# Running sums' addends in PSUM, normalization on the scalar engine, carries on the x halves and src loaded first, in a two-layer graph kernel

**Profiler page.** How to read it: one execution, slowest core, us unless ns; L and a number is a source line. 1 busy time by engine, 2 the same in 40 slices (tenths; PEclk the granted TensorE clock), 3 DMA queues, 4 the chain that set the end, 5 groups by cost and what they waited for, 6 DMA issues and landing times.

```text
span 1277.7 us, 10304 instructions
## 1 busy us (share of the span) xinstructions
PE 532.3 (42%) x2732; PEld 448.6 (35%) x2732; DVE 842.2 (66%) x1914; ACT 336.7 (26%) x1192; POOL 957.3 (75%) x994
## 2 busy tenths in 40 slices
PE   0699999999911110004433344444312322130000
PEld 0387878787710100004333344444312222130000
DVE  7889999999978887038888899866442524520000
ACT  2535555555123332002222222222120211200000
POOL 6777677777777777677777777777777777777767
PEclk9999999999965555555555555555555555555555
DMA  5999998110000001225665655521202102010000
GB/s 171 228 242 238 229 250 229 35 36 13 14 13 13 13 13 28 83 50 182 204 204 174 205 197 179 169 81 51 55 18 56 50 20 55 15 42 11 11 11 12
DMA packets 149475, 124.63 MB, mean 98 GB/s; under 512 B 119828, under 2 KB 130773, under 8 KB 143204
## 3 DMA queue, kind: packets, MB, share of 16 engines
q1 hardware_dynamic: 115828, 88.01, 23.4%
q0 software_dynamic: 31568, 22.28, 8.9%
q10 hardware_dynamic: 2016, 13.65, 2.7%
HBM read 65.36 MB, written 62.08 MB: 100 GB/s over the span
## 4 chain that ended last, share of the span: by engine, by line
POOL 45%; issue 15%; DMA 0%; POOLq 0%
POOL arena L674 29%; POOL out_dram L682 15%; POOL halves L655 1%; DMA halves<-carry,idx_carry 0%; POOLq L153 0%; POOL end_state L700 0%; POOL out_dram L704 0%; POOLq L679 0%; POOLq L692 0%; POOLq L686 0%
## 5 line engine op out<-in xcount | busy, mean ns | idle before, releaser
L603 POOL DMA_INDIRECT rows<-in_x_dram,idx_src x196 | 196.9, 1005 | 66.6 <-issue 62.6
L655 POOL DMA_INDIRECT halves<-rows,idx_dst x196 | 194.2, 991 | 61.2 <-issue 60.8
L682 POOL DMA_INDIRECT out_dram<-rows,idx_out x196 | 190.8, 973 | 62.4 <-issue 62.4
L674 POOL DMA_INDIRECT arena<-halves,idx_src x196 | 185.3, 946 | 64.6 <-issue 62.9
L674 POOL DMA_INDIRECT arena<-halves,idx_dst_s x196 | 184.9, 944 | 59.7 <-issue 59.7
L913 PE MATMUL psM<-w2p,arena 65*128 65x384 f32 x392 | 170.7, 522 | 34.0 <-ACT arena L757 17.8
L924 PEld LDWEIGHTS psR<-prods,ident 128*128 128x128 f32 x896 | 125.0, 197 | 38.6 <-DVE prods L1239 4.5
L1446 DVE TENSOR_REDUCE arena<-arena 128x896 f32<-128x1792 f32 x14 | 28.5, 2032 | 159.8 <-DMA arena<-halves,idx_dst_s 159.8
L1004 PE MATMUL psR<-ident,hd 128*128 128x128 f32 x112 | 30.9, 432 | 227.2 <-DVE hd L1503 227.2
L924 PE MATMUL psR<-prods,ident 128*128 128x112 f32 x896 | 123.8, 278 | 0.6 <-DVE prods L1239 0.6
L1004 PEld LDWEIGHTS psR<-ident,hd 128*128 128x128 f32 x112 | 22.7, 240 | 228.7 <-DVE hd L1503 228.7
(11 more groups left out here) (227 smaller groups left out, 1412.3 us busy)
## 6 DMA issues: line engine op xcount, KB each, us to landing
halves<-paired SPq DMA_DIRECT2D x24, 1024.0 KB, 7.0
paired<-halves SPq DMA_DIRECT2D x24, 1024.0 KB, 7.7
states<-hd ACTq DMA_DIRECT2D x14, 952.0 KB, 3.9
paired<-in_x_dram SPq DMA_DIRECT2D x24, 512.0 KB
out_dram<-prods SPq DMA_DIRECT2D x24, 512.0 KB, 3.1
arena<-dist_row SPq DMA_DIRECT2D x14, 448.0 KB, 6.5
rows<-in_x_dram,idx_src POOLq DMA_INDIRECT x196
halves<-in_x_dram SPq DMA_DIRECT2D x1, 3136.0 KB, 14.5
```

What stands on the lines that cost most here:

```text
L603: pool.indirect_dma_start(x_src[:, c], None, x, bass.IndirectOffsetOnAxis(ap=idx_src[:, c:c + 1], axis=0)).then_inc(landed, DMA)
L655: pool.indirect_dma_start(halves1, bass.IndirectOffsetOnAxis(ap=idx_dst[:, c:c + 1], axis=0), rows[:, c], None).then_inc(rows_out[n % 2], DMA)
L674: pool.indirect_dma_start(lring[:, b, k * GROUP + t], None, nodes1, bass.IndirectOffsetOnAxis(ap=idx[:, c:c + 1], axis=0)).then_inc(l_in[b ...
L682: pool.indirect_dma_start(out, bass.IndirectOffsetOnAxis(ap=idx_out[:, c:c + 1], axis=0), rows[:, c], None, bounds_check=bound, oob_is_err ...
```

**Starting point.**

| what | value |
|---|---|
| time, median of 3 runs | 1283.34 us (1280.85 to 1284.94) |
| the profiled execution's own time | 1279.49 us |
| its span in the trace | 1277.7 us |
| busy: PE, PEld, DVE, ACT, POOL | 532.3, 448.6, 842.2, 336.7, 957.3 us |
| five groups of 196 indirect DMAs on POOL, busy | 196.9 + 194.2 + 190.8 + 185.3 + 184.9 = 952.1 us |
| idle time between those, put down to issue | 62.6 + 60.8 + 62.4 + 62.9 + 59.7 = 308.4 us |

**Reference program.**

```python
edge_index = jnp.stack([src, dst])
h = jnp.maximum(_layernorm(x, axis=-1), 0.0)
# per edge: a small network of the edge's weight makes 384 radial factors, combined
# with spherical harmonics of edge_attr_3 and h[src]; summed into out[dst]
x = x + _L0_gnn_ref(h, edge_weight, edge_attr_3, edge_index, w1, b1, w2, b2)
h = jnp.maximum(_layernorm(x, axis=-1), 0.0)
# four heads; per edge a logit of both ends, softmax over the edges of one src,
# weighted sum of the rows at dst into out[src]
x = x + _L1_gnn_ref(h, edge_index, w, fc_w, fc_b, bias)
```

**Change tried.**

- The three loads of `src` are issued first on SyncE, as soon as `src_i` is filled, on a semaphore of their own; the constants `ident` and `flip` are loaded from ScalarE's queue. The first 14 gathers of x take their row numbers from `src_i` itself and wait for these loads only. The row of ones in `hidden` is written by ScalarE instead of VectorE.
- From chunk 1 on, centering and scaling of a chunk are no longer two VectorE operations over the chunk: ScalarE squares and rectifies each column of 32 features with a bias and a scale, 14 activations for the second; VectorE makes only the small bias and scale tables.
- The addends of the running sums lie in one PSUM bank, single, instead of two buffers in SBUF. `upper` shrinks from four slots to two, so VectorE adds it in four operations for each half chunk instead of two.
- The carry is added to the x half of its node. It is issued ahead of the last 14 scatters, once the carry is computed; partitions without a carry add to rows of their own behind the table.

```diff
-UPPER = 4
+UPPER = 2
+ADDS = (HALF - 1) // UPPER
...
+        sums0 = Sums(psT[:, 0:FEAT * GROUP], sums_at)
...
+            sp.wait_ge(prefilled, 1)
+            edge_array(src_i, src, src_in)
             sp.wait_ge(prefilled, 3)
...
-            edge_array(src_i, src)
...
-            pool.wait_ge(guessed, 1)
+            pool.wait_ge(src_in, 3 * DMA)
             for c in range(GROUP):
-                gather_x(c, x_in[0])
+                gather_x(c, x_in[0], src_i)
...
+            pool.wait_ge(guessed, 1)
             for n in range(1, CHUNKS):
...
+                if n == CHUNKS - 1:
+                    pool.wait_ge(carried, 1)
+                    pool.indirect_dma_start(halves1, bass.IndirectOffsetOnAxis(ap=idx_carry[:, 0:1], axis=0), carry[:],
+                                            None, compute_op=ALU.add).then_inc(carry_out[0], DMA)
                 for c in range(n * GROUP, (n + 1) * GROUP):
                     pool.indirect_dma_start(halves1, bass.IndirectOffsetOnAxis(ap=idx_dst[:, c:c + 1], axis=0),
                                             rows[:, c], None).then_inc(rows_out[n % 2], DMA)
...
             for b in range(2):
                 pool.wait_ge(rows_out[b], GATHERED * CHUNKS // 2)
-            pool.wait_ge(carried, 1)
-            pool.indirect_dma_start(halves1, bass.IndirectOffsetOnAxis(ap=idx_carry[:, 0:1], axis=0), carry[:],
-                                    None, compute_op=ALU.add).then_inc(carry_out[0], DMA)
             pool.wait_ge(carry_out[0], DMA)
...
+            def scale_rows(n):
+                b = n % 2
+                act.wait_ge(rstded, n + 1)
+                if n >= 2:
+                    act.wait_ge(prod_done, (n - 1) * GROUP)
+                for t in range(GROUP):
+                    scaled_row = act.activation(h0[:, b, t], x_src[:, n * GROUP + t], ACT.Relu,
+                                                bias=shift0[:, b, 1, t:t + 1], scale=rstd[:, b, t:t + 1])
+                scaled_row.then_inc(normed, 1)
...
-            dve.wait_ge(ids_in, 7 * DMA)
+            dve.wait_ge(src_in, 3 * DMA)
...
-                    if t == UPPER:
-                        add_upper(n, h, 0, UPPER).then_inc(lower_added, 1)
+                    if t and t % UPPER == 0:
+                        add_upper(n, h, t - UPPER, t).then_inc(lower_added, 1)
...
                 products(n - 1, 1 - b, 0, (
-                    prepare and (lambda: row_means(n, b)), prepare and (lambda: center(n, b)), None,
-                    back and (lambda: post(n - 2, b, 0)),
+                    prepare and (lambda: row_means(n, b)), None, None,
+                    back and (lambda: post(n - 2, b, 0)), None, None, prepare and (lambda: invert(n, b)),
                 ))
                 products(n - 1, 1 - b, 1, (
-                    back and (lambda: post(n - 2, b, 1)), prepare and (lambda: invert(n, b)),
-                    prepare and (lambda: norm(n, b)), back and (lambda: sum_terms0(n - 2, b)),
-                    prepare and (lambda: dot(n, b)), None, back and (lambda: sum_chunk0(n - 2, b)),
+                    back and (lambda: post(n - 2, b, 1)), None,
+                    None, back and (lambda: sum_terms0(n - 2, b)),
+                    None, prepare and (lambda: dot(n, b)), back and (lambda: sum_chunk0(n - 2, b)),
                 ))
```

More of the change, by code:

```diff
@@ L158, in sem @@
             return ctx.enter_context(nc.semaphore(name))
-        halves1 = nc.dram_tensor("halves1", [2 * NODES + SLOTS, FEAT], F32).ap()
+        halves1 = nc.dram_tensor("halves1", [2 * NODES + SLOTS + P, FEAT], F32).ap()
         nodes1 = halves1.rearrange("(n two) f -> n (two f)", two=2)
@@ L226, in graph_layers, with __init__ @@
         class Sums:
[L229 to L232, removed]
+            def __init__(self, terms, parts):
+                self.flat = (terms, *parts)
+                self.terms = terms.rearrange("p (f t) -> p f t", f=FEAT)
+                self.run, self.mask = (a.rearrange("p b (f t) -> p b f t", f=FEAT) for a in parts)
         arena0 = sb("arena0", [P, 7520])
         carve = carver(arena0)
-        xc = carve([2, GROUP, FEAT])
+        xc = carve([GROUP, FEAT])
         sq = carve([2, GROUP, FEAT])
@@ L281, in graph_layers @@
         rstd = sb("rstd", [P, 2, 2 * GROUP])
+        shift0 = sb("shift0", [P, 2, 2, GROUP])
         qr = sb("qr", [P, 2, HALF, MUL, 3])
@@ L284, in graph_layers @@
         carve = carver(hd[:].rearrange("p c f -> p (c f)"))
-        sums0 = Sums([carve([2, FEAT * GROUP]) for _ in range(3)])
+        sums_at = [carve([2, FEAT * GROUP]) for _ in range(2)]
         carve = carver(hd[:].rearrange("p c f -> p (c f)"))
@@ L336, in graph_layers @@
         psT, psX = psU[:, 0], psU[:, 1]
-        upper = psU.rearrange("p b (s k) -> p (b s) k", s=2)[:, :, 0:MUL * 3 * MUL].rearrange(
+        upper = psX.rearrange("p (s k) -> p s k", s=UPPER)[:, :, 0:MUL * 3 * MUL].rearrange(
             "p s (w u) -> p s w u", w=MUL)
+        sums0 = Sums(psT[:, 0:FEAT * GROUP], sums_at)
         swaps = [psT[:, k * P:(k + 1) * P].bitcast(I32) for k in range(2)]
@@ L373, in graph_layers @@
         vsq_done, vnorm, vstd, idx_src_ready = map(sem, ("vsq_done", "vnorm", "vstd", "idx_src_ready"))
-        squares0 = sem("squares0")
+        squares0, inverted = sem("squares0"), sem("inverted")
         guessed, r_guess, r_again = sem("guessed"), sem("r_guess"), sem("r_again")
-        bias_row = sem("bias_row")
+        bias_row, src_in = sem("bias_row"), sem("src_in")
         lower_added = sem("lower_added")
@@ L464, in _, with edge_array @@
         def _(sp):
-            for tile, a in ((ident[:], eye), (flip[:], flips)):
-                sp.dma_start(tile, a).then_inc(sorters_in, DMA)
-            def edge_array(tile, a):
+            def edge_array(tile, a, landed):
                 whole = a[0:last_rows].rearrange("(p c) -> p c", c=COLS)
-                sp.dma_start(tile[0:112, :], whole[0:112]).then_inc(ids_in if a is src else edges_in, DMA)
-                sp.dma_start(tile[112:P - 1, :], whole[112:P - 1]).then_inc(ids_in if a is src else edges_in, DMA)
+                sp.dma_start(tile[0:112, :], whole[0:112]).then_inc(landed, DMA)
+                sp.dma_start(tile[112:P - 1, :], whole[112:P - 1]).then_inc(landed, DMA)
                 sp.dma_start(tile[P - 1:P, 0:tail], a[last_rows:EDGES].rearrange("(p c) -> p c", p=1)
-                             ).then_inc(ids_in if a is src else edges_in, DMA)
+                             ).then_inc(landed, DMA)
+            sp.wait_ge(prefilled, 1)
+            edge_array(src_i, src, src_in)
             sp.wait_ge(prefilled, 3)
@@ L482, in _ @@
                          ).then_inc(ids_in, DMA)
-            edge_array(src_i, src)
             sp.wait_ge(prefilled, 5)
-            edge_array(dist, ew)
+            edge_array(dist, ew, edges_in)
             whole = attr[0:last_rows].rearrange("(p c) o -> p c o", c=COLS)
@@ L548, in _ @@
                 dist_load(n)
-            sp.dma_start(halves1[2 * NODES:2 * NODES + SLOTS].rearrange("(a b) d -> a (b d)", a=784),
-                         x[0:SLOTS].rearrange("(a b) d -> a (b d)", a=784)).then_inc(dumps_in, DMA)
+            sp.dma_start(halves1[2 * NODES:].rearrange("(a b) d -> a (b d)", b=32),
+                         x[0:SLOTS + P].rearrange("(a b) d -> a (b d)", b=32)).then_inc(dumps_in, DMA)
             sp.wait_ge(zeroed, 1)
@@ L574, in _ @@
             sp.wait_ge(carry_out[0], DMA)
+            for b in range(2):
+                sp.wait_ge(rows_out[b], GATHERED * CHUNKS // 2)
             fill_load(0)
@@ L600, in _, with gather_x @@
             bound = pool.to_reg(NODES - 1)
-            def gather_x(c, landed):
-                pool.indirect_dma_start(x_src[:, c], None, x, bass.IndirectOffsetOnAxis(ap=idx_src[:, c:c + 1], axis=0)
+            def gather_x(c, landed, rows_of=idx_src):
+                pool.indirect_dma_start(x_src[:, c], None, x, bass.IndirectOffsetOnAxis(ap=rows_of[:, c:c + 1], axis=0)
                                         ).then_inc(landed, DMA)
-            pool.wait_ge(guessed, 1)
+            assert GROUP <= tail
+            pool.wait_ge(src_in, 3 * DMA)
             for c in range(GROUP):
-                gather_x(c, x_in[0])
+                gather_x(c, x_in[0], src_i)
             pool.wait_ge(flagged, 1)
@@ L719, in copy_payload @@
                 act.activation(spay[:, 1 - half], of, ACT.Copy).then_inc(copied_to, 1)
+            for tile, a in ((ident[:], eye), (flip[:], flips)):
+                act.dma_start(tile, a).then_inc(sorters_in, DMA)
+            act.wait_ge(prep, 1)
+            act.activation(hidden[HIDDEN:HIDDEN + 1].rearrange("p b n -> p (b n)"),
+                           bc(ones32[HIDDEN:HIDDEN + 1, 0], 1, 2 * GROUP * P), ACT.Copy).then_inc(bias_row, 1)
             act.wait_ge(flagged, 1)
@@ L762, in squares @@
                 if first == 0:
-                    act.wait_ge(centered, n + 1)
```

(55 more changed lines are left out.)

**Predicted.** POOL was taken to bound the kernel from its first gather to its end. Gains of 2.7 us (first gather) and 1.5 us (carry), together 4.2, plus half a microsecond made 4.7 us: 1278.6 us, range 1274.5 to 1282.0 us.

**After the run.** Run time went down by 1.3%.

The changed kernel took 1265.99 us (median of 4 runs, 1264.92 to 1266.90), the kernel before 1282.09 us beside it (1279.78 to 1284.94). The ratio is 0.987 (95% interval 0.9853 to 0.9886): 1.3% or 16 us faster. The profiled execution took 1266.90 us, its span is 1265.1 us; before it was 1279.49 and 1277.7 us. So the two traces explain 12.6 us. The profiled execution of before was among the shortest of its kernel.

What follows compares the result with a forecast made beforehand.

Steps and rivals of the forecast that it cites:

- POOL bounds the kernel from its first gather on: Whole kernel: five groups of 196 indirect DMAs take 952.1 us busy and 308.4 us of issue gaps; only what moves POOL counts.
- Loading src first: Kernel start: loads issued from 1.0 us let the first gather start near 3.5 instead of 6.25 us, 2.7 us gained.
- The carry: After the scatters: it still costs 1.61 us and a gap of about 0.3, its landing hides behind 14 scatters, 1.5 us gained.
- shortens nothing by itself: Layer 0: less work for VectorE gives no shorter time by itself, since only what moves POOL counts.
- another half microsecond: Layer 0: POOL's DMAs are slower while VectorE works, so less VectorE work may give back about this much.
- The way to a slower time: Layer 0: four adds and ScalarE's longer way stretch 14 chunks by 2 us each, delaying POOL 9 us, to 1292 us.

**Why the prediction was wrong.**

It forecast 1278.6 us, 4.7 us less, and the kernel took 1265.99, 16 us less. The direction was right, the size was not.

- That POOL bounds the kernel from its first gather on was right: it issues 980 indirect DMAs, nearly all of them back to back with gaps of 0.30 us.
- Loading src first: 2.7 us forecast for an earlier first gather; it started at 3.89 instead of 6.25 us, 2.36 us gained.
- The carry: 1.5 us forecast, since its landing hides behind 14 scatters; the gap shrank from 5.28 to 1.90 us and the carry took 1.90 elsewhere, 1.48 us gained.
- The step that failed is that less work for VectorE in layer 0 "shortens nothing by itself" and may give back "another half microsecond". That term was 9.8 us in the traces. The prediction had seen that gathers are slower under VectorE's layer 0 (1005 against 944 ns) and put half a microsecond on it without working out where those nanoseconds lie. They lie in a few long holds: 32 of 392 gathers and scatters took over 1.15 us before, up to 1.80, and nine after; above 0.95 us each, that is 14.8 us before and 2.7 after. Each of the 32 starts under a VectorE operation with two SBUF operands.
- The way to a slower time, a layer 0 stretched by four adds and the longer way through ScalarE, cost nothing, but it did show: VectorE waited once for 8.53 us on ScalarE, which was itself waiting for a load, and no kernel that normalizes on VectorE has this wait. Most other steps were 0.5 us shorter, so the last index for layer 1 was ready at 507.5 us, about as before (507.2), ahead of the gather at 512.8. As POOL came 13.6 us earlier, the slack fell from 19 to 5 us.

The main cause of the outcome: an indirect DMA that POOL starts while VectorE runs an operation with two SBUF operands is held until this operation ends (1.80 us for a gather under a scan, 0.94 undisturbed), and how many meet this is set by how the rhythms of the two engines fall. Undisturbed, a DMA takes 1.25 us with its gap: 16 take 20.0 and 17 take 21.2 us. VectorE's step of a chunk took 21.43 us before, and POOL had locked to it with 16 DMAs for a step, so about 1.4 us of most full steps (21.43 less 20.0) went into holds. The change made the step 20.92 us and took most of the long holds away: POOL issued 16 or 17 DMAs for most steps and no longer stood in a fixed place to the scan, which with its addends in PSUM held none. The busy time of layer 0's gathers and scatters fell from 391.1 to 380.1 us.

That VectorE's load does not set this loss is shown by adding a useless operation to each step of the kernel before: the step grew to 21.66 us, 17 DMAs fitted while POOL gathered, and the kernel took 1276.93 instead of 1281.75 us. That is half of what the rhythm was expected to give; in the trace the busy time of layer 0's gathers and scatters fell by 5.4 us, and 3.0 came back in one longer gap between two gathers, which no run explains. Four adds instead of two, also more work for VectorE, took 1269.36, and with the addends in PSUM beside them 1268.54. So the addends' place in PSUM, which does free the scan from holding anything, gives 0.8 us between the medians there and 0.4 in the changed kernel, where putting them back into SBUF took 1266.36; neither stands clear of the runs' spread.

The parts do not add up: four adds with the addends in PSUM alone gave 13.0 us, normalization on ScalarE alone 7.6, the src loads and the carry alone 6.3, the whole 16. The first two draw on the same loss: alone they took 10.5 and 5.4 us off the busy time of layer 0's gathers and scatters, and the whole change 11.0.

Open: how much of the 9.8 us each part owes within the whole change; only the addends' place was tried there. Open too: which of two possible rhythms POOL falls into. With the useless operation it ran 17 DMAs for a step while it gathered and fell back to 16, with holds of 1.75 us, while it scattered, though 17 undisturbed scatters (0.96 and 0.30 us each, 21.4 us) would have fitted too. An added operation also moves those behind it within the step, so the runs do not separate the step's length from the spacing inside it. Open as well: 3.5 of the 16 us, by which the medians of the runs differ more than the two traces do; the runs of before spread over 5 us, those of after over 2. That they settle into different rhythms from run to run is a guess that no trace shows.

**What to carry to other kernels.**

Where GpSimd issues indirect DMAs back to back and bounds the kernel, look at single durations and not at means: a few long ones among many equal ones point to an operation of VectorE that starts just ahead of them. Look there for operations with two SBUF operands, and compare VectorE's period with a whole number of DMAs before counting what one hold costs: removing one may only move the loss to another, and a longer period can be faster. The count is a guide and not a forecast: one period held 17 DMAs in one stretch of a run and 16 in another. Judge the parts of a change together, since two that feed on the same loss do not add.

**What the runs showed of the hardware.**

A VectorE operation with two SBUF operands holds the issue of an indirect DMA that starts under it: a scan of 1.08 us made it 1.74 to 1.80 us instead of 0.94 to 0.96 where it started 0.03 to 0.12 us into the scan and 1.06 where it started 0.77 us into it; a multiplication of 0.51 us made it 1.24. The same scan with one operand in PSUM held none: 0.94 us for a gather that started 0.27 us into it. The Trainium skill, page "SBUF — State Buffer", section "Who interferes with whom", says: "A DVE instruction with two SBUF inputs contends with a GpSimd instruction that reads SBUF". The traces agree with that: each of these DMAs reads its row numbers from SBUF. The same section of the Trainium skill says that a probe showed `tensor_tensor` not stalling a DMA, and infers that it leaves descriptor generation free. Here a `tensor_tensor` delayed the issue of an indirect DMA, 1.24 against 0.94 us, and the measurement decides; whether the reading of the row numbers or the making of descriptors was held, no run shows.

Two SBUF operands are not all that can hold one. In the runs with normalization on ScalarE alone and with the src loads and the carry alone, one scatter each took 1.95 and 1.96 us while VectorE ran a `TENSOR_SCALAR` and a `MEMSET` of 0.76 us, with a two-operand operation of 0.30 us only behind them; no run takes these apart.

VectorE's own durations do not show the contest: in the kernel before its scan took 1.08 or 1.09 us whether it held a gather or not. An indirect DMA that adds in memory took POOL 1.60 or 1.61 us to issue in seven of the eight traces and 2.17 in the other, a plain scatter 0.96.
